# First cross-attention of a two-layer decoder: the order of the value products, and the last norm moved from VectorE to ScalarE

## The chip, the core and the metric

The kernel runs on one core of a Trainium2 chip. A core has TensorE (PE: matrix products into PSUM, with weight loads shown apart as PEld), VectorE (DVE), ScalarE (ACT), GpSimd (POOL) and SyncE (SP, which issues DMAs here). Each engine works through its own queue in order; they meet through semaphores. The metric is the device time of one execution in microseconds (us), lower is better.

## The reference, cut to what matters

The input is x (16 batches, 256 rows, 128 columns) and a context (16 batches, 64 rows, 96 columns). Six blocks follow one another, each as `x = layernorm(x + block(x))`: a Mamba block, the first cross-attention, a switch feed-forward, self-attention, a second cross-attention, a quantised feed-forward. The change touches the second of them only. For each batch it computes, with 16 heads of 64:

```python
q, k, v = x @ w_q, ctx @ w_k, ctx @ w_v          # by heads
p = softmax(q @ k.T * 64 ** -0.5)                # over the 64 rows of the context
x = layernorm(x + (p @ v) @ w_out + b_out)       # mean and variance over 128 columns
```

## The kernel before

Each block is a stage of its own; a stage ends before the next begins. The stage of the first cross-attention (`xattn0_stage`, tiles named `xa_...`) first folds the weights: the queries' and keys' weights and the context give `kall` for all batches, the values' and the output weights give `wvo`. What is left per batch (unit u of 16, 256 rows as two tiles q = 0, 1 of 128 rows) is:

- front (a), unit u: V (L888), the products of the context `cu` with `wvo`, four matmuls of 96 rows by 64 columns with 512 moving columns into the lower (partitions 0 to 63) or upper (64 to 127) half of the PSUM tile `tp`; `xT`, the transposed x (L894). ACT copies both out (`vp` L925, `xT` L928). POOL adds the bias (`xb` L999).
- middle (b), unit u - 1: the scores S0 and S1 (L863) into the PSUM tiles `sps`; DVE takes maximum (L954), difference (L957), sum (L961) and reciprocal (L964); ACT the exponential (L920); POOL multiplies by the reciprocal (norm0, norm1: L989).
- back (c), unit u - 2: T0 and T1 (L853), the transposed weights of the two tiles, into the same `tp` as V; ACT copies each out (pT, L916); the output product into `ops` (L877); then DVE adds (`r` L969), takes statistics and variance (`layer_norm_stats`, L134, L138, L141), POOL takes rstd = (variance + eps) to the power -0.5 (L157), and DVE writes `xo` = (r - mean) * rstd in two operations (`layer_norm_out`, L150). SP stores `xo` (L805).

`three_deep` runs steps 0 to 17. Step u does the front of unit u, the middle of u - 1 and the back of u - 2; steps 2 to 15 do all three, step 16 has no front, step 17 only a back. The order of a step is written out by hand for each engine:

- PE: T0, S0, T1, S1, output product, V, xT. T0 waits for the copy of V and for norm0; T1 waits for the copy of T0 (one `tp` for all three) and for norm1.
- ACT: pT0, pT1, exponential 0, exponential 1, copy of V, copy of xT.
- DVE: maximum and difference of tile 0, then of tile 1, sum and reciprocal of tile 0, then of tile 1, `r`, statistics, variance, `xo`.
- POOL: norm0, norm1, rstd, `xb`.

Each engine's progress is counted by a `Steps` object: a semaphore with a fixed list of named steps.

Of the kernel before, what the change touches and what calls it, by code (L numbers as in the profile page):

```python
# [11 lines left out]
P = 128  # L12
# [708 lines left out]
def xattn0_stage(nc, x_in, x_out, w):  # L721
# [3 lines left out]
    NT = T // P  # L725
# [3 lines left out]
    with Stage(nc, "xa") as s:  # L729
# [23 lines left out]
        mv = s.sb("mv", [P, NT, 2])  # L753
        rstd = s.sb("rstd", [P, NT])
        xo = s.sb("xo", [P, NT, D])
        sps = [s.ps(f"sps{q}", [P, NH, S]) for q in range(NT)]
        tp = s.ps("tp", [P, PAIRS, P])
        xps = s.ps("xps", [P, 512])
# [18 lines left out]
        pool_b = Steps(s, "pool_b", ["norm0", "norm1"], 1)  # L777
        pe_c = Steps(s, "pe_c", ["T0", "T1", "out"], 1)
        act_c = Steps(s, "act_c", ["T0", "T1"], 1)
        dve_c = Steps(s, "dve_c", ["r", "stats", "aggr", "var", "xo"], 1)  # L780
        pool_c = Steps(s, "pool_c", ["rstd"], 1)
        block = s.block()

# [5 lines left out]
        @block.sync  # L789
        def _(sp):  # L790
            for dst, src in loads:
                sp.dma_start(dst[:], src).then_inc(w_ld, 16)

            sp_c.begin(sp)

            def load(u, k):

                wait(sp, pool_a, "xb", u - 2)
                wait(sp, pe_a, "V", u - 2)
                sp.dma_start(xt[k][:], x_in[u]).then_inc(x_ld[k], 16)  # L800
                sp.dma_start(cu[k][:], ctx_u[u]).then_inc(c_ld[k], 16)

            def store(u):
                wait(sp, dve_c, "xo", u)
                sp.dma_start(x_out[u], xo[:]).then_inc(st, 16)  # L805
                sp.wait_ge(st, 16 * u + 16)
                sp.sem_inc(sp_c.sem, sp_c.step("stored"))
            loads_ahead(sp, U, load, store)

        @block.tensor  # L810
        def _(pe):
            for steps in (pe_a, pe_b, pe_c):
                steps.begin(pe)
            pe.wait_ge(w_ld, LOADED)
            for g in range(NH // 4):

                if g >= 2:
                    pe.wait_ge(w_act, g - 1)
                    pe.wait_ge(w_dve, 2 * (g - 1))
                for a in range(4):  # L820
                    m = pe.matmul(sps[g % 2][0:DC, 2 * a:2 * a + 2, :], wkT[:, 4 * g + a, :], wqT[:, 4 * g + a, :],
                                  start=True, stop=True)
                m.then_inc(w_mm, 1)
                for a in range(4):
                    m = pe.matmul(sps[g % 2][0:DC, 8 + 2 * a:10 + 2 * a, :], wvT[:, 4 * g + a, :],
                                  wo[:, 4 * g + a, :], start=True, stop=True)
                m.then_inc(w_mm, 1)
            pe.wait_ge(w_act, NH // 4)
            pe.wait_ge(w_dve, 2 * (NH // 4))
            for h in range(NH):  # L830

                if h >= 2:
                    pe.wait_ge(w_act, NH // 4 + h - 1)
                    pe.wait_ge(w_dve, 2 * (NH // 4) + h - 1)
                for c in range(2):
                    m = pe.matmul(sps[h % 2][:, 8 * c:8 * c + 8, :], mT[:, h, :], ctxT[:, 512 * c:512 * c + 512],
                                  start=True, stop=True)
                m.then_inc(w_mm, 1)
            pe.wait_ge(w_act, NH // 4 + NH)
            pe.wait_ge(w_dve, 2 * (NH // 4) + NH)  # L840

            def step(u, k, in_a, in_b, in_c):
                ub, uc = u - 1, u - 2

                def turn_weights(q):

                    if q == 0:
                        wait(pe, act_a, "V", min(u - 1, U - 1) if isinstance(u, int) else u - 1)
                    else:
                        wait(pe, act_c, "T0", uc)  # L850
                    wait(pe, pool_b, f"norm{q}", uc)
                    for a in range(PAIRS):
                        m = pe.transpose(tp[:, a, :], e[k][q][:, 2 * a:2 * a + 2, :].rearrange("p h s -> p (h s)"),  # L853
                                         ident[:])
                    m.then_inc(pe_c.sem, pe_c.step(f"T{q}"))

                def scores(q):

                    if q == 0:
                        wait(pe, act_a, "xT", ub)  # L860
                    wait(pe, dve_b, f"sub{q}", ub - 1)
                    for c in range(2):
                        m = pe.matmul(sps[q][:, 8 * c:8 * c + 8, :], xT[:, q * P:(q + 1) * P],  # L863
                                      kall[:, ub, 8 * c:8 * c + 8, :], start=True, stop=True)
                    m.then_inc(pe_b.sem, pe_b.step(f"S{q}"))

                for q in range(NT):
                    if in_c:
                        turn_weights(q)
                    if in_b:  # L870
                        scores(q)
                if in_c:
                    wait(pe, dve_c, "r", uc - 1)
                    for q in range(NT):
                        wait(pe, act_c, f"T{q}", uc)
                        for a in range(PAIRS):
                            m = pe.matmul(ops[:, q * D:(q + 1) * D], pT[q][:, a, :], vp[k][:, a, :],  # L877
                                          start=(a == 0), stop=(a == PAIRS - 1))
                    m.then_inc(pe_c.sem, pe_c.step("out"))
                if in_a:  # L880

                    pe.wait_ge(c_ld[k], load_count(u, k))
                    wait(pe, act_a, "V", u - 1)
                    if in_c:
                        wait(pe, act_c, "T1", uc)
                    for half in range(2):
                        for c in range(2):
                            m = pe.matmul(tp[S * half:S * half + S, 4 * c:4 * c + 4, :], cu[k][:],  # L888
                                          wvo[:, half, 4 * c:4 * c + 4, :], start=True, stop=True)
                    m.then_inc(pe_a.sem, pe_a.step("V"))  # L890
                    pe.wait_ge(x_ld[k], load_count(u, k))
                    wait(pe, act_a, "xT", u - 1)
                    for t in range(NT):
                        m = pe.transpose(xps[:, t * P:(t + 1) * P], xt[k][:, t, :], ident[:])  # L894
                    m.then_inc(pe_a.sem, pe_a.step("xT"))
            three_deep(pe, U, step)

        @block.scalar
        def _(sc):
            for steps in (act_a, act_b, act_c):  # L900
                steps.begin(sc)
            for g in range(NH // 4):
                sc.wait_ge(w_mm, 2 * g + 1)
# [6 lines left out]
            def step(u, k, in_a, in_b, in_c):  # L910
                ub, kb, uc = u - 1, 1 - k, u - 2
                if in_c:
                    for q in range(NT):
                        wait(sc, pe_c, f"T{q}", uc)
                        wait(sc, pe_c, "out", uc - 1)
                        nc.scalar.activation(pT[q][:], tp[:], ACT.Copy).then_inc(act_c.sem, act_c.step(f"T{q}"))  # L916
                if in_b:
                    for q in range(NT):
                        wait(sc, dve_b, f"sub{q}", ub)
                        nc.scalar.activation(e[kb][q][:], e[kb][q][:], ACT.Exp,  # L920
                                             scale=SCALE).then_inc(act_b.sem, act_b.step(f"exp{q}"))
                if in_a:
                    wait(sc, pe_a, "V", u)
                    wait(sc, pe_c, "out", u - 2)
                    nc.scalar.activation(vp[k][:], tp[:], ACT.Copy).then_inc(act_a.sem, act_a.step("V"))  # L925
                    wait(sc, pe_a, "xT", u)
                    wait(sc, pe_b, "S1", u - 1)
                    nc.scalar.activation(xT[:], xps[:, 0:T], ACT.Copy).then_inc(act_a.sem, act_a.step("xT"))  # L928
            three_deep(sc, U, step)

        @block.vector
        def _(dve):
# [13 lines left out]
            def step(u, k, in_a, in_b, in_c):  # L946
# [18 lines left out]
                if in_c:  # L965
                    wait(dve, pe_c, "out", uc)
                    wait(dve, pool_a, "xb", uc)
                    wait(dve, dve_c, "xo", uc - 1)
                    nc.vector.tensor_tensor(r[:], xb[k][:], ops[:, 0:NT * D].rearrange("p (t d) -> p t d", t=NT),  # L969
                                            ALU.add).then_inc(dve_c.sem, dve_c.step("r"))  # L970
                    wait(dve, dve_c, "r", uc)
                    layer_norm_stats(dve, uc, r, stats, mv, dve_c)
                    wait(dve, sp_c, "stored", uc - 1)
                    layer_norm_out(dve, uc, r, mv, rstd, xo, dve_c, pool_c, "xo")
            three_deep(dve, U, step)

        @block.gpsimd
# [1727 lines left out]
```

## Time and profile before

| | us |
|---|---|
| median of 3 runs (lowest, highest) | 1659.41 (1650.18, 1662.52) |
| profiled execution: its run, its span | 1659.4, 1657.5 |
| busy: PE / PEld | 1240.9 (75%) / 712.7 (43%) |
| busy: DVE | 1159.9 (70%) |
| busy: ACT | 816.3 (49%) |
| busy: POOL | 850.0 (51%) |

The span is the profiled execution from its first to its last instruction; 1.9 us of its run lie around it. Busy times are averages over six stages with different limits, so they say little on one stage. Records of matmuls are modelled at their ends and overlap: a matmul shown with 0.59 us is followed by the next after 0.43. In a row of the timeline, "x8" merges eight instructions that follow closely, and the square brackets give the idle time of the engine before it and who ended it.

### The profile page before, as it was taken

The numbers are of one execution on the slowest core, as the hardware profiler recorded it, in microseconds if no ns is written. First come the engines' busy times: TensorE is split into PE (matmuls) and PEld (weight loads), VectorE is DVE, ScalarE is ACT, GpSimd is POOL, SyncE is SP. The second block draws the span as 40 slices with busy tenths as digits, with TensorE's granted clock in tenths as the row PEclk, the third lists the DMA queues.
The fourth block names the chain that finished last, engine by engine and source line by source line (L and its number), as shares of the span: only waits on it lengthen the run. The fifth ranks groups of instructions, "written<-read, shape, count | busy, mean of one in ns | idle before, by whom it ended". The sixth has DMA issues, their size and how long they took to land. (4 is left out here: it accounts for less than half of the span.)

```text
span 1657.5 us, 24080 instructions
## 1 busy us (share of the span) xinstructions
PE 1240.9 (75%) x7417; PEld 712.7 (43%) x7444; DVE 1159.9 (70%) x2245; ACT 816.3 (49%) x1337; POOL 850.0 (51%) x891
## 2 busy tenths in 40 slices
PE   4789989989987489999544873599999994773333
PEld 1333444444433336666443773255555552441222
DVE  1699998999989147888542654466676762677886
ACT  3687678578662134444203662166666673222222
POOL 1688989889887004344325454756666621220000
PEclk9799999999989599999856997699999997556566
DMA  4131132132130300000183001000000001111111
GB/s 149 44 102 47 69 109 71 52 111 79 41 101 0 78 4 18 28 21 24 50 247 103 21 24 45 17 8 14 15 14 18 8 8 34 32 38 46 39 51 32
DMA packets 83110, 83.37 MB, mean 50 GB/s; under 512 B 9888, under 2 KB 71904, under 8 KB 82496
## 3 DMA queue, kind: packets, MB, share of 16 engines
q1 hardware_dynamic: 79552, 75.46, 14.7%
q0 software_dynamic: 2304, 4.79, 0.9%
q10 hardware_dynamic: 1152, 1.85, 0.3%
q8 instruction: 53, 0.87, 0.2%
q14 instruction: 49, 0.40, 0.1%
HBM read 63.85 MB, written 18.24 MB: 50 GB/s over the span
## 5 line engine op out<-in xcount | busy, mean ns | idle before, releaser
L655 POOL TENSOR_TENSOR mb_g<-mb_h,mb_crep 128x1024 f32<-128x1024 f32 x128 | 300.5, 2359 | 63.7 <-DVE mb_h L586 54.9
L586 DVE TENSOR_TENSOR_SCAN mb_h<-mb_dA,mb_dBx 128x1024 f32<-128x1024 f32 x128 | 291.5, 2278 | 9.2 <-issue 8.6
L349 PE MATMUL mb_yps<-mb_g,mb_ident 128*128 128x512 f32 x512 | 254.2, 621 | 28.2 <-POOL mb_g L655 28.2
L579 DVE TENSOR_TENSOR mb_dBx<-mb_du,mb_dBx 128x1024 f32<-128x1024 f32 x128 | 155.0, 1211 | 40.5 <-POOL mb_du L687 31.4
L459 ACT ACTIVATE mb_dA<-mb_dl,mb_a_neg 128x510 f32<-128x510 f32 x256 | 166.3, 710 | 24.2 <-DVE mb_h L586 23.9
L1886 DVE TENSOR_REDUCE sa_mx<-sa_mps 128x3 f32<-128x384 f32 x256 | 130.6, 552 | 54.6 <-PE sa_mps L1696 52.5
L1813 ACT ACTIVATE sa_p<-sa_sps 128x384 f32<-128x384 f32 x256 | 112.2, 493 | 95.8 <-PE sa_sps L1712 94.1
L349 PEld LDWEIGHTS mb_yps<-mb_g,mb_ident 128*128 128x128 f32 x512 | 98.7, 197 | 123.9 <-issue 71.0
L989 POOL TENSOR_TENSOR xa_e<-xa_e,xa_rc 128x1024 f32<-128x1024 f32 x32 | 60.2, 1901 | 113.7 <-DVE xa_rc L964 113.7
L336 PE MATMUL mb_dBx<-mb_bc,mb_sel 128*128 128x512 bf16 x234 | 74.0, 392 | 16.1 <-DVE mb_h L586 15.0
L157 POOL TENSOR_TENSOR qf_rstd<-qf_mv,qf_half_neg 128x4 f32<-128x4 f32 x8 | 8.1, 1007 | 145.1 <-DVE qf_mv L141 145.1
L369 PE MATMUL mb_wk<-mb_xnT,mb_w_tap 128*128 128x512 f32 x128 | 63.4, 621 | 1.8 <-ACT mb_xnT L465 0.9
L877 PEld LDWEIGHTS xa_ops<-xa_vp,xa_pT 128*128 128x128 f32 x512 | 60.5, 194 | 7.2 <-issue 7.2
L863 PE MATMUL xa_sps<-xa_kall,xa_xT 128*128 (+1 forms) x128 | 61.6, 606 | 1.0 <-ACT xa_xT L928 1.0
L336 PEld LDWEIGHTS mb_dBx<-mb_bc,mb_sel 128*128 128x128 bf16 x256 | 23.9, 100 | 88.0 <-issue 52.4
L877 PE MATMUL xa_ops<-xa_vp,xa_pT 128*128 128x128 f32 x512 | 60.5, 277 | 0.0
L916 ACT ACTIVATE xa_pT<-xa_tp 128x1024 f32<-128x1024 f32 x32 | 32.8, 1024 | 47.0 <-PE xa_tp L853 47.0
L1310 PE MATMUL ff_hps<-ff_xsT,ff_w1t 128*128 128x128 f32 x320 | 45.3, 289 | 13.9 <-DVE ff_hb L1463 13.9
L920 ACT ACTIVATE xa_e<-xa_e 128x1024 f32<-128x1024 f32 x32 | 33.8, 1057 | 43.1 <-DVE xa_e L957 43.1
L1521 POOL DMA_INDIRECT x_sorted<-ff_x,ff_slot x32 | 31.5, 984 | 40.2 <-DVE ff_ended L1440 30.9
L853 PE MATMUL xa_tp<-xa_ident,xa_e 128*128 128x128 f32 x256 | 35.8, 286 | 20.7 <-ACT xa_vp L925 12.4
L1696 PE MATMUL sa_mps<-sa_mask_q,sa_identb 128*128 128x256 bf16 x256 | 51.4, 283 | 0.0
(354 smaller groups left out, 2949.3 us busy)
## 6 DMA issues: line engine op xcount, KB each, us to landing
mb_crep<-mb_c_rows SPq DMA_DIRECT2D x64, 512.0 KB, 4.0
ff_w<-ff_w_w SPq DMA_DIRECT2D x2, 2048.0 KB, 12.5
x_sorted<-ff_xs SPq DMA_DIRECT2D x1, 2640.0 KB, 17.2
ff_xs<-x_sorted SPq DMA_DIRECT2D x10, 264.0 KB, 5.0
mb_xt<-x SPq DMA_DIRECT2D x8, 256.0 KB, 4.0
x<-mb_xo SPq DMA_DIRECT2D x8, 256.0 KB, 2.3
xa_xt<-x SPq DMA_DIRECT2D x16, 128.0 KB, 2.2
x<-xa_xo SPq DMA_DIRECT2D x16, 128.0 KB, 1.8
```

What stands on the lines that cost most here:

```text
L336: m = pe.matmul(dBx[S % RP][:, e, :], sel[:, 2 * i + e, :], bc[u % 2][:], start=True, stop=True)
L349: m = pe.matmul(yps[:], ident[:], g[S % R][:, e, :], start=False, stop=(i == Q - 1 and e == 1))
L369: m = pe.matmul(wk[:], w_tap[:, c, j * P:(j + 1) * P], xnT[:, :, c:c + T], start=(c == 0), stop=(c == DC - 1))
L459: a = A(dA[S % R][:, e, :, 1:], dl[j][:, :, 1:], ACT.Exp, scale=a_neg[:, j, 2 * i + e:2 * i + e + 1])
L579: V.tensor_tensor(dBx[S % RP][:], du[j][:].unsqueeze(1).broadcast_to([P, 2, N]), dBx[S % RP][:], ALU.mult).then_inc(dBx_done, 1)
L586: V.tensor_tensor_scan(h[S % R][:].rearrange("p e n -> p (e n)"), dA[S % R][:].rearrange("p e b t -> p (e b t)"), dBx[S % RP][:].rearrange ...
L655: G.tensor_tensor(g[S % R][:], h[S % R][:], crep[:, 2 * i:2 * i + 2, :], ALU.mult).then_inc(g_done, 1)
L863: m = pe.matmul(sps[q][:, 8 * c:8 * c + 8, :], xT[:, q * P:(q + 1) * P], kall[:, ub, 8 * c:8 * c + 8, :], start=True, stop=True)
L877: m = pe.matmul(ops[:, q * D:(q + 1) * D], pT[q][:, a, :], vp[k][:, a, :], start=(a == 0), stop=(a == PAIRS - 1))
L989: nc.gpsimd.tensor_tensor(e[kb][q][:], e[kb][q][:], rc[:, q, :].unsqueeze(2).broadcast_to([P, NH, S]), ALU.mult).then_inc(pool_b.sem, pool ...
L1813: A(p[q % 2][:, h % 4, :], sps[h % 2][:, 0:3 * P], ACT.Exp).then_inc(exp_done, 1)
L1886: V.tensor_reduce(mx[:, h, :], mps[(NH * u + h) % MR][:, 0:3 * P].rearrange("p (b k) -> p b k", k=P), axis=AX.X, op=ALU.max).then_inc(max_ ...
```

## The change

In V the two loops change places: before, both column halves c of the lower output half came first and then both of the upper; now lower and upper alternate. In the back, DVE no longer writes `xo`. It writes `shift` = -mean * rstd (128 x 2), and ACT writes `xo` = r * rstd + shift in two ACTIVATEs (Identity, with per-row scale and bias) at the end of its step, after the copy of xT. A new `Steps` object `act_o` counts them; the store and DVE's next `r` wait for it in place of `dve_c`. DVE's wait for the store before moves to ACT.

```diff
-        dve_c = Steps(s, "dve_c", ["r", "stats", "aggr", "var", "xo"], 1)
+        dve_c = Steps(s, "dve_c", ["r", "stats", "aggr", "var", "shift"], 1)
+        act_o = Steps(s, "act_o", ["xo"], 1)
...
             def store(u):
-                wait(sp, dve_c, "xo", u)
+                wait(sp, act_o, "xo", u)
...
-                    for half in range(2):
-                        for c in range(2):
+                    for c in range(2):
+                        for half in range(2):
                             m = pe.matmul(tp[S * half:S * half + S, 4 * c:4 * c + 4, :], cu[k][:],
                                           wvo[:, half, 4 * c:4 * c + 4, :], start=True, stop=True)
...
@@ scalar, end of step @@
+                if in_c:
+                    wait(sc, dve_c, "shift", uc)
+                    wait(sc, sp_c, "stored", uc - 1)
+                    for q in range(NT):
+                        i = nc.scalar.activation(xo[:, q, :], r[:, q, :], ACT.Identity, bias=shift[:, q:q + 1],
+                                                 scale=rstd[:, q:q + 1])
+                    i.then_inc(act_o.sem, act_o.step("xo"))
...
@@ vector, end of step @@
-                    wait(dve, dve_c, "xo", uc - 1)
+                    wait(dve, act_o, "xo", uc - 1)
...
-                    wait(dve, sp_c, "stored", uc - 1)
-                    layer_norm_out(dve, uc, r, mv, rstd, xo, dve_c, pool_c, "xo")
+                    wait(dve, pool_c, "rstd", uc)
+                    nc.vector.scalar_tensor_tensor(shift[:], mv[:, :, 0], -1.0, rstd[:], ALU.mult,
+                                                   ALU.mult).then_inc(dve_c.sem, dve_c.step("shift"))
```

## Rows read from the trace of the kernel before

**Rows 1.** Stretches: length, PE, PEld, DVE, ACT, POOL busy, granted clock, DMA.
```profile
640.00:790.00 150.00, 139.33 (x828) 94.41 (x826) 130.96 (x197) 67.56 (x75) 61.99 (x48) 1.00 0.08 24
...
619.50:626.40 6.90, 4.75 (x12) 3.01 (x13) 1.45 (x3) 2.00 (x3) 4.44 (x3) 0.51 0.08 23
...
807.30:810.70 3.40, 3.35 (x16) 3.35 (x17) 0.60 (x2) 1.02 (x1) 0.41 (x1) 0.50 0.15 43
```

**Rows 2.** Timeline of one step, T1 to T1: start, length, engine, line, operation.
```profile
711.30 1.04 PE L853 MATMUL xa_tp<-xa_ident,xa_e 128*128 128x128 f32 x8
...
714.38 1.22 DVE L954 TENSOR_REDUCE xa_mx<-xa_sps 128x16 f32<-128x1024 f32 x1
...
717.55 1.94 PE L888 MATMUL xa_tp<-xa_wvo,xa_cu 96*64 96x512 f32 x8
...
718.44 3.76 POOL L989 TENSOR_TENSOR xa_e<-xa_e,xa_rc 128x1024 f32<-128x1024 f32 x2 [6.79 <-DVE xa_rc L964]
...
719.63 1.02 ACT L925 ACTIVATE xa_vp<-xa_tp 128x1024 f32<-128x1024 f32 x1 [1.60 <-PE xa_tp L888]
...
720.80 1.09 PE L853 MATMUL xa_tp<-xa_ident,xa_e 128*128 128x128 f32 x8 [0.93 <-ACT xa_vp L925]
...
721.11 1.11 DVE L141 TENSOR_SCALAR xa_mv<-xa_mv 128x2 f32<-128x2 f32 x1
...
721.72 1.88 PE L863 MATMUL xa_sps<-xa_kall,xa_xT 128*128 x4
722.02 1.02 ACT L916 ACTIVATE xa_pT<-xa_tp 128x1024 f32<-128x1024 f32 x1 [1.09 <-PE xa_tp L853]
...
722.30 0.71 POOL L157 TENSOR_TENSOR xa_rstd<-xa_mv,xa_half_neg 128x2 f32<-128x2 f32 x1
...
722.98 0.73 POOL L999 TENSOR_TENSOR xa_xb<-xa_xt,xa_bias 128x256 f32<-128x256 f32 x1
723.11 0.94 DVE L150 TENSOR_SCALAR xa_xo<-xa_r,xa_mv,xa_rstd 128x128 f32<-128x128 f32 x2 [0.89 <-POOL xa_rstd L157]
...
723.44 1.04 PE L853 MATMUL xa_tp<-xa_ident,xa_e 128*128 128x128 f32 x8
...
723.97 1.21 DVE L954 TENSOR_REDUCE xa_mx<-xa_sps 128x16 f32<-128x1024 f32 x1
```

**Rows 3.** Timeline of steps 2 and 17, the first and the last with a back.
```profile
621.65 1.97 PE L853 MATMUL xa_tp<-xa_ident,xa_e 128*128 128x128 f32 x8 [4.39 <-POOL xa_e L989]
...
626.60 1.04 PE L853 MATMUL xa_tp<-xa_ident,xa_e 128*128 128x128 f32 x8
...
629.39 1.23 DVE L954 TENSOR_REDUCE xa_mx<-xa_sps 128x16 f32<-128x1024 f32 x1
...
805.18 1.06 PE L853 MATMUL xa_tp<-xa_ident,xa_e 128*128 128x128 f32 x8 [2.86 <-POOL xa_e L989]
...
806.28 1.02 ACT L916 ACTIVATE xa_pT<-xa_tp 128x1024 f32<-128x1024 f32 x1 [3.55 <-PE xa_tp L853]
...
807.36 1.97 PE L853 MATMUL xa_tp<-xa_ident,xa_e 128*128 128x128 f32 x8 [1.11 <-ACT xa_pT L916]
...
816.06 0.60 DVE L150 TENSOR_SCALAR xa_xo<-xa_r,xa_mv,xa_rstd 128x128 f32<-128x128 f32 x2 [0.88 <-POOL xa_rstd L157]
```

**Rows 4.** Timeline, the next stage: 64-wide products into one output half.
```profile
879.30 2.42 PE L1074 MATMUL ff_xps<-ah_wo,ah_vT 128*64 128x128 f32 x20 [0.78 <-ACT ah_vT L1088]
```

**Rows 5.** Timeline, the next stage: its shift on DVE and its norm on ACT.
```profile
954.17 0.16 DVE L1497 SCALAR_TENSOR_TENSOR ff_shift<-ff_mv,ff_rstd 128x2 f32<-128x2 f32 x1 [0.77 <-POOL ff_rstd L1529]
...
954.37 0.88 ACT L1369 ACTIVATE ff_xo<-ff_r,ff_shift,ff_rstd 128x128 f32<-128x128 f32 x2
```

**Rows 6.** L1902 (self-attention): its sixteen runs (ns, shortest, median, longest), then the longest.
```profile
L1902 DVE TENSOR_TENSOR sa_mx<-sa_mx,sa_qs x16: 215/216/494, 1075.0 to 1365.9; 128x32 f32<-128x32 f32 x16
...
1074.83 0.62 POOL L1985 CAST sa_ks<-sa_ra 128x512 bf16<-128x512 f32 x1
...
1075.03 0.49 DVE L1902 TENSOR_TENSOR sa_mx<-sa_mx,sa_qs 128x32 f32<-128x32 f32 x1
```

More of the change, by code:

```diff
@@ L755, in xattn0_stage @@
         xo = s.sb("xo", [P, NT, D])
+        shift = s.sb("shift", [P, NT])
         sps = [s.ps(f"sps{q}", [P, NH, S]) for q in range(NT)]
@@ L899, in _ @@
         def _(sc):
-            for steps in (act_a, act_b, act_c):
+            for steps in (act_a, act_b, act_c, act_o):
                 steps.begin(sc)
```

## The prediction

> **What bounds the kernel now.** I read the page first (engine shares, then the forty slices), then the stage of the first cross-attention, about 605 to 818 us, by stretches, then one unit of it instruction by instruction, and last its first and last units. In 640 to 790 us TensorE (PE) has records in 139.33 of 150 us, VectorE (DVE) in 130.96, ScalarE (ACT) in only 67.56, and the granted clock is 1.00, the 2.4 GHz level [rows 1]. One unit is one batch, and one step of the pipeline takes 12.1 us (723.44 - 711.30) [rows 2]. Call the two transposes of the weights T0 and T1, the two score products S0 and S1, ACT's copies of the turned weights pT0 and pT1, and the context's values V.
>
> Two loops have nearly the same length. PE: from T0 everything is back to back through V; ACT copies V out (L925, 719.63 for 1.02 us), and T0 of the next step waits for that, 0.93 us idle [rows 2]. DVE: maxima, differences, sums and the norm fill it, with the first maximum starting as xo ends (723.97 against 723.11 + 0.94) and one 0.89 us wait for POOL's rstd [rows 2]. ACT is about half idle, but its queue is in order, and it stands inside PE's loop: T1 may not write the bank until pT0 has emptied it. Now pT0 starts as soon as T0 is done: T0 at 720.80, pT0 from 722.02 to 723.04, T1 at 723.44 behind S0 [rows 2]. pT0 has 0.4 us to spare; that is what the reader should take along.
>
> **Part 1, the order of the values' products.** Nothing is added or removed: eight records before and after. The question is whether the halves already run together. S0 shows four records of 512 columns in 1.88 us; V shows eight of 512 columns in 1.94 us [rows 2]. So V runs two at a time already. That it is the two halves, not two passes of one product, follows from the 64-wide products of L1074, which all go to the same half: 20 records of 128 columns take 2.42 us [rows 4], 0.12 each, the pace of one at a time. Four pairs at S's pace need the 1.88 us that S takes, so the gain is at most 0.06 us per V, 1 us over sixteen. Were the new order to break the pairs, V would take about 3.6 us, 1.7 more; PE will idle longer than that elsewhere (part 3), so most of it would be hidden, and it would be 1.7 x 14 = 24 us if that cover were gone. I take 0, since nothing in the new order hinders two halves more than the old one, and since V will not be on the path.
>
> **Part 2, the two xo operations leave DVE.** They take 0.94 us there [rows 2]; shift comes in, 0.16 us for the same operation and size in the next stage (L1497) [rows 5]; the wait for rstd stays. DVE gets some 0.8 us of room per step. That is worth little: S0 ends at 723.60 (721.72 + 1.88), and the first maximum now starts at 723.97 [rows 2], so it can come 0.35 us earlier. Ahead of S0's end there is nothing for DVE to do, so this pays only while DVE bounds.
>
> **Part 3, xo goes to the end of ACT's step.** xo waits for shift; behind it in ACT's queue stand pT0, pT1 and both exponentials of the next step; PE waits for pT0 with T1, S1, the output product and V. When is shift there? Not before rstd is, and that comes late: POOL makes rstd after both normalisations, 718.44 + 3.76 = 722.20, then 722.30 to 723.01 [rows 2]. DVE's own variance step is held there too: L141 runs 1.11 us and ends at 722.22. pT0 started at 722.02, so it will now stand at least a microsecond behind a wait, and two operations more. The store's semaphore, also waited for, is long there; the two DMA issues move with xo on SP and have two steps of slack.
>
> This closes a new loop, from T1 to the next T1, which I add up from rows:
> T1 to the second maximum, where DVE does wait for S1: 629.39 - 626.60 = 2.79 [rows 3]. Second maximum to the end of the second normalisation: 722.20 - 714.38 = 7.82 [rows 2]. From there to shift's end: see below, 1.58. Shift's end to the first xo 0.04 (954.37 against 954.17 + 0.16), both xo 0.88 [rows 5]. pT0 1.02 and 0.06 to T1 (807.36 against 806.28 + 1.02) [rows 3]. Sum 14.19 us.
>
> **How long shift takes** no row shows for this place. The lower bound: it starts 0.10 after rstd as xo does now and takes 0.16, so 722.20 to 723.27, 1.07 us. The upper: POOL starts xb (L999) at 722.98, before DVE sees rstd, and it runs until 723.71; the two xo take 0.94 us beside it and 0.60 in the last step, where there is no xb [rows 3]. shift reads two operands from SBUF, mv and rstd. The nearest row for such an operation beside POOL is L1902, 0.22 us as a rule: once it took 0.49 and ended at 1075.52, 0.07 after POOL's cast ended (1074.83 + 0.62) [rows 6]. So shift would end at 723.78, 1.58 after the normalisation. I take this end, since xb and the cast are both running when DVE's operation arrives.
>
> The Trainium skill (SBUF — State Buffer, Who interferes with whom) says that a VectorE instruction with two SBUF inputs is blocked by a GpSimd instruction that reads SBUF until that one is done. By that rule the sum takes 1.58, without it 1.07; the row of L1902 agrees with the rule.
>
> **The sum.** T1 of step 2 is at 626.60 and nothing ahead of it changes; T1 of step 17 is at 807.36 [rows 3]: fifteen periods, 12.05 each. New: fourteen of 14.19, and one of 13.68 (in step 16 no xb is made, so 1.07): 212.3, T1 of step 17 at 838.9, 31.6 later. In the tail xo ended at 816.66; now shift ends at 816.22, then 0.04 + 0.88, 817.14: 0.5. Together +32.1. The profiled execution took 1659.4 (span 1657.5 and 1.9 around it), which is also the median of the runs: 1691.5 us. No other stage is touched.
>
> **The rivals.**
> Shift not held (0.17): the chain is 13.68 everywhere; 15 x 13.68 - 180.8 + 0.5 = +24.9, 1684 us. For it: shift is tiny. Against: L1902, and L141, which is just as tiny.
> The clock falls (0.22): PE's idle time in front of T1 becomes 14.19 - 9.50 (T1 to the next T0) - 2.80 (T0 to S0's end) = 1.9 us in each step. In 619.5 to 626.4 the granted clock was 0.51 and in 807.3 to 810.7 it was 0.50, the 1.2 GHz level [rows 1]; ahead of these PE had been idle for 4.39 us, and for 2.86 and 1.11 us around one T0 [rows 3]. With 0.93 per step it stayed at 1.00. 1.9 lies between. At the low level T took 1.97 for 1.04 [rows 3]; T1 and S1 are 2.6 us of the new loop, and 1.6 more in every second step is 12 us: 1703 us.
> Not slower (0.04): ACT's wait is hidden and DVE's room is what counts. That needs shift by 721.44 (T1's 723.44 less 0.06, 1.02 and 0.92), where POOL is still busy with the second normalisation; it decides only if POOL's chain comes 1.8 us earlier against PE than now (723.27 at best). Then PE's own loop, 12.1, would remain, at best with V at half: 1.94 - 0.97, 1 us x 15: 1645 to 1659 us. In the order of ACT's queue I see nothing that gives that lead.
> The halves did not run together until now, and the change makes them: then V is about 1 us shorter. Since PE waits for pT0 in the new loop, this changes nothing there, and it is no case of its own: 1691 again.
> The forecast itself has 0.48; 0.09 is left to mixtures, such as the next copy overlapping the end of xo by 0.1 us (719.63 + 1.02 against what follows it), 1.5 us in all.
>
> **Numbers.** Predicted 1691 us. The own range of the likeliest case is 1686 to 1697, the runs of one kernel here lying up to 12 us apart. Range for 8 in 10: it takes in the unheld case below and the clock's case above, 1679 to 1706. About 1% is what a measurement of this kernel can tell from no change. Faster by over 1%: 0.03; within 1%: 0.05; slower by over 1% (over 1676): 0.92, since all of the first three cases lie there.
>
> **What would show each step.** Right: T1 to T1 near 14.2 us in the stage; pT0 starting as the second xo ends; ACT's idle time in front of xo put down to DVE's shift, some 2 to 3 us each; PE's in front of T1 to ACT's pT0, about 1.9; shift near 0.7 us with xb beside it and 0.16 in the last two steps; V still eight records in 1.9; the stage ending 32 us later, and the rest as before. Wrong: shift at 0.16 throughout (1684); a granted clock under 1.00 in the stage (1703); T1 still waiting for S0 alone, or V at about 1 us, would say that I misread the loop or the pairs.

## The result, and the profile after

| | before | after |
|---|---|---|
| median (lowest to highest), us | 1654.80 (1648.95 to 1662.52), 4 runs | 1692.18 (1686.79 to 1699.97), 4 runs |
| profiled execution, span | 1657.5 | 1698.1 |
| busy: DVE | 1159.9 | 1157.9 |
| busy: ACT | 816.3 | 827.2 |

The changed kernel is slower: ratio 1.0227, 95% interval 1.0156 to 1.0298, 37 us. Predicted were 1691 us, range 1679 to 1706. The kernel before has a fourth run here, 1648.95 us, which takes its median from 1659.41 to 1654.80.

The same stretch of the stage as in [rows 1], and three short ones of the stage, the last of them behind it (columns as there; profile after):

```profile
640.00:790.00 150.00, 120.83 (x677) 77.36 (x675) 108.88 (x154) 62.87 (x83) 53.66 (x43) 0.98 0.07 20
701.90:705.20 3.30, 3.30 (x6) 1.39 (x5) 0.15 (x1) 1.85 (x2) 0.00 (x0) 0.50 0.17 47
759.90:763.20 3.30, 3.30 (x6) 1.24 (x5) 0.00 (x0) 1.97 (x2) 0.00 (x0) 0.50 0.18 47
817.90:821.20 3.30, 3.30 (x8) 1.75 (x7) 0.00 (x1) 1.97 (x2) 0.00 (x0) 0.50 0.00 0
```

Both engines that had bounded the stage now wait: PE has records in 120.83 of 150 us (139.33 before), DVE in 108.88 (130.96 before). Nothing became busier in their place, so the stage is bound by a chain of waits, not by an engine. In three short stretches the granted clock is 0.50, the 1.2 GHz level.

One step from T1 to T1, to be laid beside [rows 2] (timeline after; L855 is the T products, L865 the scores, L890 V, L918 the pT copies, L935 xo on ACT):

```profile
716.35 1.09 PE L855 MATMUL xa_tp<-xa_ident,xa_e 128*128 128x128 f32 x8 [1.65 <-ACT xa_pT L918]
...
719.19 1.22 DVE L963 TENSOR_REDUCE xa_mx<-xa_sps 128x16 f32<-128x1024 f32 x1 [1.86 <-PE xa_sps L865]
...
722.66 1.94 PE L890 MATMUL xa_tp<-xa_wvo,xa_cu 96*64 96x512 f32 x8
...
723.37 3.76 POOL L999 TENSOR_TENSOR xa_e<-xa_e,xa_rc 128x1024 f32<-128x1024 f32 x2 [8.99 <-DVE xa_rc L973]
...
725.80 1.09 PE L855 MATMUL xa_tp<-xa_ident,xa_e 128*128 128x128 f32 x8 [0.84 <-ACT xa_vp L927]
...
726.73 1.88 PE L865 MATMUL xa_sps<-xa_kall,xa_xT 128*128 x4
727.23 0.71 POOL L157 TENSOR_TENSOR xa_rstd<-xa_mv,xa_half_neg 128x2 f32<-128x2 f32 x1
727.91 0.72 POOL L1009 TENSOR_TENSOR xa_xb<-xa_xt,xa_bias 128x256 f32<-128x256 f32 x1
727.98 0.68 DVE L983 SCALAR_TENSOR_TENSOR xa_shift<-xa_mv,xa_rstd 128x2 f32<-128x2 f32 x1 [0.82 <-POOL xa_rstd L157]
...
728.69 0.88 ACT L935 ACTIVATE xa_xo<-xa_r,xa_shift,xa_rstd 128x128 f32<-128x128 f32 x2 [2.67 <-DVE xa_shift L983]
729.47 1.00 ACT L918 ACTIVATE xa_pT<-xa_tp 128x1024 f32<-128x1024 f32 x1
...
730.53 1.10 PE L855 MATMUL xa_tp<-xa_ident,xa_e 128*128 128x128 f32 x8 [1.92 <-ACT xa_pT L918]
```

The step is 14.18 us (730.53 - 716.35), where [rows 2] had 12.14 (723.44 - 711.30). Follow it backwards: T1 waited 1.92 us for pT0; pT0 stood behind xo; xo had waited 2.67 us for shift; shift waited for rstd and then ran 0.68 us, ending with xb (727.98 + 0.68 = 728.66, xb at 728.63); rstd waited for POOL's second normalisation (723.37 + 3.76 = 727.13). DVE waits 1.86 us for S1, which it never did in [rows 2].

The instructions that make and use shift over the whole stage (ns shortest, median, longest), and the waits from 640 to 800 us in total (us, times, longest):

```profile
L983 DVE SCALAR_TENSOR_TENSOR xa_shift<-xa_mv,xa_rstd x16: 160/680/682, 641.4 to 856.1; 128x2 f32<-128x2 f32 x16
...
ACT xa_xo L935 <- DVE xa_shift L983: 28.7, 11, 2.7
...
PE xa_tp L855 <- ACT xa_pT L918: 20.4, 11, 1.9
```

The balance of the two profiled executions. T1 of step 2 came at 626.60 and now at 629.61, of which 2.8 us were there before the stage's first V (607.98, now 610.77). From there to T1 of step 17: 180.8 before, 216.8 now, +36.1. From that T1 to xo's end 9.3 and 10.75, +1.4. Together 40.5, and the spans differ by 40.6: nothing comes from a later stage. The 2.8 us lie ahead of the stage, where no version changes anything, and are no part of the loss: over all the profiled executions of this document T1 of step 2 comes between 619.0 and 630.3 us. So the way from T1 of step 2 to T1 of step 17 compares two kernels better than their times do. Of the fifteen steps, eleven take 14.14 to 14.39 us, the last 13.46, and three 15.69, 15.86 and 15.76. The last start of such a step and its neighbours (timeline after, PE), then the stage's last step:

```profile
700.66 1.09 PE L855 MATMUL xa_tp<-xa_ident,xa_e 128*128 128x128 f32 x8 [1.92 <-ACT xa_pT L918]
701.59 3.43 PE L865 MATMUL xa_sps<-xa_kall,xa_xT 128*128 x4
704.81 2.35 PE L879 MATMUL xa_ops<-xa_vp,xa_pT 128*128 128x128 f32 x18
...
844.41 0.16 DVE L983 SCALAR_TENSOR_TENSOR xa_shift<-xa_mv,xa_rstd 128x2 f32<-128x2 f32 x1 [0.82 <-POOL xa_rstd L157]
...
846.44 1.97 PE L855 MATMUL xa_tp<-xa_ident,xa_e 128*128 128x128 f32 x8 [2.65 <-ACT xa_pT L918]
848.20 5.53 PE L879 MATMUL xa_ops<-xa_vp,xa_pT 128*128 128x128 f32 x32
```

S1 takes 3.43 us there in place of 1.88: it lies in the stretch of 701.9 to 705.2 with the clock at 0.50. Three such stretches cost 1.5 to 1.7 us each against the ordinary 14.17, 4.8 us in all. At 844.41 no xb runs, and shift takes 0.16.

### The profile page after: what moved, and what is told of

The parts are those of the page before. It is cut to its first block and busy times, and to the rows that moved or that the text cites. A ratio compares the mean times of both kernels' runs of the same rounds, so it can differ in the third digit from the quotient of the medians.

```text
span 1698.1 us, 24092 instructions
## 1 busy us (share of the span) xinstructions
PE 1254.5 (74%) x7417; PEld 716.5 (42%) x7444; DVE 1157.9 (68%) x2229; ACT 827.2 (49%) x1369; POOL 850.1 (50%) x891
## 5 line engine op out<-in xcount | busy, mean ns | idle before, releaser
L855 PE MATMUL xa_tp<-xa_ident,xa_e 128*128 128x128 f32 x256 | 38.1, 296 | 47.7 <-ACT xa_pT L918 28.6
L963 DVE TENSOR_REDUCE xa_mx<-xa_sps 128x16 f32<-128x1024 f32 x32 | 39.2, 1224 | 47.2 <-PE xa_sps L865 47.1
L865 PE MATMUL xa_sps<-xa_kall,xa_xT 128*128 (+1 forms) x128 | 66.5, 647 | 1.0 <-ACT xa_xT L930 1.0
L855 PEld LDWEIGHTS xa_tp<-xa_ident,xa_e 128*128 128x128 f32 x256 | 30.1, 151 | 64.5 <-ACT xa_pT L918 24.9
```

## The experiments

All ratios are against the kernel before on the same chip. Steps are T1 to T1 in the profiled execution, in the middle of the stage; the first and the last ones differ a little.

### Each part alone

```diff
 e1: the kernel before
-                    for half in range(2):
-                        for c in range(2):
+                    for c in range(2):
+                        for half in range(2):
 e2: the changed kernel with that loop put back
```

Expected of the first:

> The kernel before with part 1 alone: V alternates between the halves, xo stays on DVE. My theory (the halves run together already): V stays eight records in 1.9 us, step 12.1 us, time within 3 us of before. Rival (in the old order the halves run one after the other and the new order joins them): V near 1 us, up to 13 us faster. Other rival (alternation breaks the pairs): V near 3.6 us and up to 24 us slower.

Measured: 1658.56 us, ratio 1.0000 (0.9983 to 1.0017); steps of 12.04 and 12.13 us. Its V products, all sixteen groups of eight (ns shortest, median, longest):

```profile
L888 PE MATMUL xa_tp<-xa_wvo,xa_cu x128: 592/592/644, 609.3 to 792.5; 96*64 96x512 f32 x128
```

The order does nothing: V is 1.94 us in all sixteen. Expected of the second:

> The changed kernel without part 1: V in its old order, xo at the end of ACT's step. My theory (all of the loss comes from ACT's queue): step 14.2 us, stage 32 to 40 us longer than before, time within 4 us of the changed kernel. Rival (part 1 carries some of the loss or hides some of it): it moves by more than 5 us away from the changed kernel.

Measured: 1694.98 us, ratio 1.0230 (1.0204 to 1.0255), within 3 us of the changed kernel. Steps of 14.15 and 14.18 us, one of 15.84. The whole loss is in the moved norm.

### The same operations one step later

```diff
+                def normalise(v): ...        # the waits for shift and stored, and the two xo of unit v
                 if in_c:
                     for q in range(NT):
                         ...                  # pT0, pT1
+                    normalise(uc - 1)        # from step 3 on; the last unit after step 17
...
-                if in_c:
-                    wait(sc, dve_c, "shift", uc)
-                    ...                      # xo at the end of the step
```

> The changed kernel with the same two xo operations on ACT one step later, behind pT0 and pT1 of the next step, where shift is long there. My theory (the wait at that place costs, not the operations): step back to 12.1 us, time within 5 us of before, since PE's own loop from T0 to the next T0 is 12.1 us; DVE's relief of 0.8 us per step buys nothing. Rival (the two operations on ACT cost by themselves, 0.88 us a step): 13 us slower than before. Other rival (DVE was the bound): step 11.4 us, 10 us faster than before.

Measured: 1653.79 us, ratio 0.9989 (0.9963 to 1.0015). Its timeline (L916 is xo, L926 pT, L995 shift):

```profile
702.33 1.02 ACT L926 ACTIVATE xa_pT<-xa_tp 128x1024 f32<-128x1024 f32 x1 [0.91 <-PE xa_tp L855]
703.38 0.68 DVE L995 SCALAR_TENSOR_TENSOR xa_shift<-xa_mv,xa_rstd 128x2 f32<-128x2 f32 x1 [0.82 <-POOL xa_rstd L157]
...
703.85 1.04 PE L855 MATMUL xa_tp<-xa_ident,xa_e 128*128 128x128 f32 x8
...
704.93 1.02 ACT L926 ACTIVATE xa_pT<-xa_tp 128x1024 f32<-128x1024 f32 x1 [1.57 <-PE xa_tp L855]
705.85 0.87 ACT L916 ACTIVATE xa_xo<-xa_r,xa_shift,xa_rstd 128x128 f32<-128x128 f32 x2
```

xo starts with no wait of its own, and T1 follows S0 again. The same two operations on the same engine cost nothing in this place, so it is the place that costs. Steps are 12.04 and 12.13 us: DVE's relief buys nothing while PE's own loop is 12.1 us.

### The wait alone

```diff
 the previous kernel, at the end of ACT's step
+                if in_c:
+                    wait(sc, dve_c, "shift", uc)
```

> The previous kernel, with the wait for shift put back at the end of ACT's step while the two xo operations stay behind pT1. My theory: the loop is the one of the changed kernel less 0.88 us, 13.3 us a step, 15 x 1.25 = 19 us slower than before, or a few more where the clock falls; so the wait carries 1.2 of the 2.1 us and the operations 0.9. Rival (the operations are the cost, the wait is hidden): as e3. Rival (the wait is all of it): as the changed kernel.

Measured: 1683.15 us, ratio 1.0142 (1.0123 to 1.0160): 24 us, not 19. Steps of 13.55 and 13.9 us, not 13.3. Two steps of its timeline (shift and pT0, L997 and L926):

```profile
720.14 0.68 DVE L997 SCALAR_TENSOR_TENSOR xa_shift<-xa_mv,xa_rstd 128x2 f32<-128x2 f32 x1 [0.82 <-POOL xa_rstd L157]
720.99 1.02 ACT L926 ACTIVATE xa_pT<-xa_tp 128x1024 f32<-128x1024 f32 x1 [2.80 <-DVE xa_shift L997]
...
733.59 0.68 DVE L997 SCALAR_TENSOR_TENSOR xa_shift<-xa_mv,xa_rstd 128x2 f32<-128x2 f32 x1 [0.82 <-POOL xa_rstd L157]
734.81 1.02 ACT L926 ACTIVATE xa_pT<-xa_tp 128x1024 f32<-128x1024 f32 x1 [3.07 <-DVE xa_shift L997]
```

The expectation missed a term: pT0 starts 0.17 us after shift's end in one step (720.99 - 720.82) and 0.54 in the next (734.81 - 734.27). In the changed kernel xo follows shift by 0.03 and pT0 begins 0.10 before xo ends. The long gaps (0.54 to 0.58) stand in the even steps, where the loop of two steps starts again between the wait and pT0; in step 17, which is behind the loop and has the same waits, the gap is 0.04 (829.51 to 829.55). A likely reading, which no run isolates, is that ACT's queue works through what stands ahead of pT0 in the loop (the waits counted by the loop's index, and its branch) while xo runs, and has to do it after the wait when nothing runs. So the wait carries about 1.6 of the 2.1 us a step and the operations about 0.5, where I had 1.2 and 0.9.

### Is shift held by xb?

```diff
 the changed kernel, POOL
                     wait(pool, dve_c, "r", u - 2)
+                    if in_c:
+                        wait(pool, dve_c, "shift", uc)
                     nc.gpsimd.tensor_tensor(xb[k][:], ...
```

> The changed kernel, with POOL's xb made to wait for shift, so that POOL reads nothing while DVE makes shift. My theory (shift is held by xb): shift takes 0.16 us in place of 0.68, step 13.7 us in place of 14.2, 15 x 0.5 = 7 us faster than the changed kernel, and PE's idle time before T1 falls from 1.9 to 1.4 us, so the clock no longer falls in the middle of the stage, 5 us more. Rival (shift is slow for a reason of its own, such as a late operand): it stays near 0.68 and the time stays.

Measured: 1681.61 us, ratio 1.0147 (1.0104 to 1.0190), 11 us less than the changed kernel; steps of 13.64 and 13.66. From its trace (the source line's durations, then a T1, then the granted clock from 640 to 800 us):

```profile
L983 DVE SCALAR_TENSOR_TENSOR xa_shift<-xa_mv,xa_rstd x16: 160/160/163, 637.5 to 839.0; 128x2 f32<-128x2 f32 x16
...
707.78 1.09 PE L855 MATMUL xa_tp<-xa_ident,xa_e 128*128 128x128 f32 x8 [1.28 <-ACT xa_pT L918]
...
640.00:800.00 160.00, 134.74 (x786) 88.07 (x785) 117.71 (x178) 71.53 (x93) 60.39 (x46) 1.00 0.07 21
```

One wait added makes all sixteen shifts 0.16 us: it was xb that held them, 0.52 us a step. The Trainium skill (SBUF — State Buffer, Who interferes with whom) says that a VectorE instruction with two SBUF inputs contends with a GpSimd instruction that reads SBUF. Here 0.68 us beside xb against 0.16 without it agrees.

### Is V's pair the two halves, and is V on the path?

In the next two the value products of both halves go to the lower one from step 2 on; the upper half's values are left out, and the lower half holds the wrong products.

```diff
+                    first = int(isinstance(u, int) and u < 2)
...
-                            m = pe.matmul(tp[S * half:S * half + S, ...
+                            m = pe.matmul(tp[S * half * first:S * half * first + S, ...
```

> The kernel before, with all four value products of a batch written to the lower output half from step 2 on (what the upper half would hold is left out, and the lower half holds the wrong products). My theory (the pairs of V are the two halves): V takes 3.6 us in place of 1.94, all of it in PE's loop, step 13.8 us, 13 x 1.7 = 22 us slower than before. Rival (the pairs are the two passes of one product): V stays at 1.94 and the time stays.

> The changed kernel with the same edit: all value products to the lower half (the upper half's are left out of the output in the same way). My theory (PE idles 1.9 us in front of T1, so V is not on the path): V 3.6 us, PE's idle time before T1 down to about 0.2 us, step still 14.2 us, time within 5 us of the changed kernel, and no fall of the clock in the middle of the stage. Rival (PE's loop still counts): 22 us slower than the changed kernel.

Measured: on the kernel before 1681.75 us, ratio 1.0134 (1.0087 to 1.0182), steps of 13.75 and 13.83; on the changed kernel 1689.65 us, ratio 1.0208 (1.0173 to 1.0244), steps of 14.15 and 14.18. Rows of PE, first on the kernel before (L889 is V), then on the changed one (L891):

```profile
705.63 3.65 PE L889 MATMUL xa_tp<-xa_wvo,xa_cu 96*64 96x512 f32 x8
...
710.57 1.09 PE L853 MATMUL xa_tp<-xa_ident,xa_e 128*128 128x128 f32 x8 [0.91 <-ACT xa_vp L926]
```

```profile
700.11 3.65 PE L891 MATMUL xa_tp<-xa_wvo,xa_cu 96*64 96x512 f32 x8
...
705.04 1.09 PE L855 MATMUL xa_tp<-xa_ident,xa_e 128*128 128x128 f32 x8 [0.91 <-ACT xa_vp L928]
...
707.95 1.09 PE L855 MATMUL xa_tp<-xa_ident,xa_e 128*128 128x128 f32 x8
```

V grows from 1.94 to 3.65 us once both halves are one: the pairs were the halves, in the old order too. The same 1.7 us cost 24 us in the kernel before and nothing in the changed one, where PE had idled that long ahead of T1.

### The clock

```diff
 the changed kernel, PE, between S0 and T1
+                    if in_c and in_b and q == 0:
+                        wait(pe, dve_c, "r", uc - 1)
+                        for _ in range(2):
+                            pe.matmul(ops[:, 256:512], ident[:], kall[:, 0, 0:4, :], start=True, stop=True)
```

> The changed kernel, with two idle products of 256 columns (0.86 us of PE) into an unused half of a PSUM bank between S0 and T1. My theory (the clock falls in three steps because PE idles 1.9 us at a stretch there): granted clock 1.00 throughout the middle of the stage, all steps 14.2 us, 5 us faster than the changed kernel's profiled execution. Rival (the falls have another cause): the three long steps of 15.7 us stay, or the filler costs 0.9 us a step.

Measured: 1689.56 us, ratio 1.0214 (1.0171 to 1.0257); steps of 14.15 and 14.18 throughout. Filler, the T1 behind it and the granted clock from 640 to 800 us:

```profile
701.99 1.03 PE L877 MATMUL xa_ops<-xa_kall,xa_ident 128*128 128x256 f32 x4
703.96 1.09 PE L855 MATMUL xa_tp<-xa_ident,xa_e 128*128 128x128 f32 x8 [0.94 <-ACT xa_pT L922]
...
640.00:800.00 160.00, 138.56 (x790) 91.84 (x787) 119.27 (x173) 68.51 (x90) 60.74 (x47) 1.00 0.07 20
```

The filler costs no time and no step is long: from T1 of step 2 to T1 of step 17 it is 211.7 us, where the changed kernel took 216.8. The clock stayed at 1.00 there in the four profiled kernels with less idle time of PE before T1 (about 1.0 us here, 1.3 to 1.4 with xb behind shift, at most 0.24 with one half, 1.3 to 1.6 with the wait alone), and fell in both that keep 1.8 to 1.9 (three times in the changed kernel, once in fifteen steps in the one with the old order). These are single executions; by the medians the filler's 2.6 us lie inside the spread of 10 to 13 us between runs of either kernel. That idle time brings the falls is supported, not settled.

### A version that beats both

PE's loop is shortened: V goes ahead of the output product, its copy gets four buffers (steps unrolled by four) and stands between the two exponentials. In the first, xo is on ACT behind pT1 and xb behind shift; in the second, xo stays on DVE and xb does not wait. The edit, shortened to the order of each engine:

```diff
 PE, within a step
-                out; V; xT
+                V; out; xT
 ACT, within a step
-                pT0; pT1; exp0; exp1; vp; xT; xo(uc)
+                pT0; pT1; xo(uc - 1); exp0; vp; exp1; xT
...
-                    wait(sc, pe_c, "out", u - 2)
-                    nc.scalar.activation(vp[k][:], tp[:], ACT.Copy)...
+                    wait(sc, pe_c, "out", u - 4)
+                    nc.scalar.activation(vp[k4][:], tp[:], ACT.Copy)...
```

> xo on ACT behind pT0 and pT1 as in the kernel with the norm later, xb behind shift, and PE's loop shortened: V ahead of the output product (four buffers for its copy, steps unrolled by four), and ACT copies V between the two exponentials. T0 then no longer waits for the copy of V. My theory: the next bound is the way from the second maximum over the first normalisation (5.96 us in the rows of before) to T0, S0 and the next maximum, and DVE's own work without xo, both 11.4 us: step 11.4 to 11.6 us, 14 x 0.6 = 8 us faster than before. Rival (DVE or ACT is late in another place): step 12.1 us, as before.

> The same with xo left on DVE as before (and xb not waiting): only PE's loop is shorter. My theory (DVE's loop was as long as PE's): the step stays at 12.0 to 12.1 us and the time within 2 us of before, so moving the norm pays only together with the shorter PE loop. Rival (PE's loop alone was the bound): as fast as the previous one.

Measured: 1651.36 us, ratio 0.9959 (0.9939 to 0.9979), most steps 11.5 us; and with xo on DVE 1657.42 us, ratio 0.9995 (0.9978 to 1.0013), most steps 12.0 to 12.1. T0 and T1 of the first (L867; L929 is xo, L894 V), then a T0 of the second:

```profile
715.67 1.06 PE L867 MATMUL xa_tp<-xa_ident,xa_e 128*128 128x128 f32 x8 [0.29 <-POOL xa_e L1023]
...
718.29 1.04 PE L867 MATMUL xa_tp<-xa_ident,xa_e 128*128 128x128 f32 x8
...
720.28 0.87 ACT L929 ACTIVATE xa_xo<-xa_r,xa_shift,xa_rstd 128x128 f32<-128x128 f32 x2
...
720.97 1.94 PE L894 MATMUL xa_tp<-xa_wvo,xa_cu 96*64 96x512 f32 x8
```

```profile
721.36 1.06 PE L866 MATMUL xa_tp<-xa_ident,xa_e 128*128 128x128 f32 x8 [0.84 <-POOL xa_e L1010]
```

T0 waits 0.29 us for the first normalisation and no more for V's copy. From T1 of step 2 to T1 of step 17 the first takes 173.7 us and the second 180.9, against 180.8 before. The moved norm, in its later place and with xb behind shift, is worth 0.4% once PE's loop is short; how much of that is xb's, no run separates. The later norm alone and the shorter loop alone are each worth nothing measurable, since before the change two loops had the same 12.1 us.

## Why the prediction was right, point by point

**The time and its sign.** 1691 against 1692.18: the sign, the place and the size are right. That the two numbers are so close is luck. The sum was 32.1 us on top of 1659.4; measured are 37.4 on top of 1654.8, so a base that was high and a sum that was low cancel, and the kernel's runs lie 13 us apart. The sum itself fits the versions in which the same loop runs and the clock does not fall: 31.8 us above the kernel before with one half, 31.7 with the filler.

**Part 1, nothing.** Right: ratio 1.0000 with it alone. The reading of eight records in the time of four held, and the run with one half shows what the pairs were (1.94 against 3.65 us). That its price would be hidden behind PE's wait was right as well.

**Part 2, DVE's room worth little.** Right: the steps are 12.04 and 12.13 us with xo elsewhere on ACT.

**Part 3, the new loop.** 14.19 predicted, 14.15 to 14.18 measured in most steps. By terms (716.35 to 730.53): T1 to the second maximum 2.84 for 2.79; to the second normalisation's end 7.94 for 7.82; to shift's end 1.53 for 1.58; shift to xo 0.03 for 0.04; the two xo 0.88; pT0 and the way to T1 together 0.96 from xo's end for 1.08, since pT0 starts 0.10 before xo ends. The errors cancel.

**How long shift takes.** 0.68 us, held by xb: the upper end was taken, and the run with xb behind shift shows the cause and its price, 0.52 us a step. In the last two steps, without xb, it takes 0.16. The last period was 13.46 for 13.68.

**The clock.** Here the forecast case missed a term, and a sign that the prediction itself had named as wrong, a granted clock under 1.00 in the stage, came true. It kept the clock at 1.00; in the profiled execution it fell three times, 4.8 us, and the output product of the tail took 5.53 us where it had taken 4.49 (timeline before):

```profile
809.12 4.49 PE L877 MATMUL xa_ops<-xa_vp,xa_pT 128*128 128x128 f32 x32
```

The rival gave a fall 1.6 us, and 1.5 to 1.7 were measured, but its own rows do not lead there: 2.6 us of T1 and S1 at T's rate (1.97 for 1.04) would be 2.3 more. In the trace T1 kept its 1.09 us and only S1 was slow (3.43 for 1.88), so the size came out right by luck. The rival also had a fall every second step, where it was three of fifteen. The case that came true lies between the two. The 1700 us of the profiled execution lie nearer to the rival's 1703 than to 1691, but 2.8 of them came from ahead of the stage, and it was the slowest of the four runs.

**The rivals.** Shift not held: excluded by 0.68 us. Not slower: excluded; the lead of 1.8 us that it needed did not come. The share of wait and work in the loop, which the expectation of the wait-only run put at 1.2 and 0.9 us, was mis-sized: about 1.6 and 0.5.

## What to carry to other kernels

Before an operation goes to an engine that looks half idle, ask when its operand is ready and what stands behind it in that engine's queue: ACT was busy 45% of the stage [rows 1], and a wait of 2.7 us with 0.88 us of work behind it, in front of a copy that PE needs, cost 2.1 us a step; the wait alone cost 1.6 of them. The same two operations two copies further down cost nothing. Where two loops have the same length, relieving one engine shows nothing until the other loop is shortened too.

## What the runs showed of the hardware that I had not expected

In the run with the wait alone, the ACTIVATE behind the wait and the waits that follow it began 0.17 us after shift's end within the loop's two steps, 0.54 where the loop starts again in between, and 0.04 behind the loop; in the changed kernel the xo that is itself first in line began 0.03 after it. The products of the two 64-wide output halves run together whether they alternate or stand half by half: V's length was 1.94 us in both orders.
